# Clearing semaphores inside the next stage, and a wait for scatter-adds moved to the next stage's loads

## What was changed

The blocks of their own for the clears are gone. Each stage from the scan on clears, at the head of GpSimd's own program, the semaphores that were released before it and not cleared yet (a set keeps what has been cleared); the scan now also clears those of moe0. The wait for the last scatter-adds leaves the end of the MoE stage; SyncE waits for the same two counts ahead of the first load of the scan and of the tail. The tiles y, from which the scatter-adds read, are allocated once for the whole program, so that no later stage uses their place while a scatter-add still reads it.

```diff
--- before.py
+++ after.py
@@ -398,7 +398,7 @@
         w123 = [sb(f"w123{p}", [P, 3 * P]) for p in range(ring)]
         sil = [sb(f"sil{p}", [P, CAP]) for p in range(2)]
         h = [sb(f"h{p}", [P, CAP]) for p in range(2)]
-        y = [[sb(f"y{p}{k}", [P, P]) for k in range(2)] for p in range(2)]
+        y = moe.y
         shared_sil, shared_h = sb("shared_sil", [P, SEQ]), sb("shared_h", [P, SEQ])
 
         banks = [bank(f"bank{k}") for k in range(8)]
@@ -445,8 +445,12 @@
                     sp.dma_start(dst, src).then_inc(done, 16)
             wait_table(sp, rt)
 
+        stale = released_semaphores(nc, c)
+
         @block.gpsimd
         def _(pool):
+            for first, end in stale:
+                pool.sem_clear(range(first, end))
             if not routed:
                 route = RoutePool(pool, rt)
                 route.begin()
@@ -494,9 +498,6 @@
                     pool.indirect_dma_start(moe.sums[k][:, :],
                                             bass.IndirectOffsetOnAxis(ap=rows[:, e:e + 1], axis=0),
                                             y[r % 2][k][:, :], None, compute_op=ALU.add).then_inc(added[k], 16)
-            for k in range(CHAINS):
-                pool.wait_ge(added[k], n_pairs * 16)
-
         @block.vector
         def _(dve):
             row_links = Chain(dve, row_chain)
@@ -894,9 +895,13 @@
 
         block = ctx.enter_context(nc.Block())
 
+        stale = released_semaphores(nc, c)
+
         @block.sync
         def _(sp):
             route = RouteSync(sp, rt)
+            for k in range(CHAINS):
+                sp.wait_ge(before.added[k], E // CHAINS * 16)
 
             def load(b):
                 if b >= 2:
@@ -2294,20 +2303,17 @@
     return wt
 
 
-def clear_semaphores(nc):
-
-    used = sorted(int(n) for n in nc.released_uncleared_semaphores)
+def released_semaphores(nc, c):
+
+    used = sorted({int(n) for n in nc.released_uncleared_semaphores} - c.emptied)
+    c.emptied |= set(used)
     runs = []
     for n in used:
         if runs and runs[-1][1] == n:
             runs[-1][1] = n + 1
         else:
             runs.append([n, n + 1])
-    with nc.Block() as block:
-        @block.gpsimd
-        def _(pool):
-            for first, end in runs:
-                pool.sem_clear(range(first, end))
+    return runs
 
 
 def finish(nc, x, out, background):
@@ -2331,6 +2337,7 @@
             return ctx.enter_context(nc.semaphore(n))
 
         c = Bag()
+        c.emptied = set()
         x = sb("x", [P, NT, P], F32)
         for n, shape, dt in (
                 ("minus_half", [P, TILES], F32), ("eps", [P, 1], F32), ("eps_squashed", [P, 1], F32), ("ident", [P, P], F32), ("ones", [P, P], F32), ("upto", [P, P], F32),
@@ -2351,6 +2358,7 @@
         sums = [[dram(f"sums{k}_{j}", (T + CAP, P)) for j in range(CHAINS)] for k in range(2)]
         c.zeros = sb("zeros", [P, ZROWS * P])
         c.q_i = [sb(f"q_i{k}", [P, HM * P], I32) for k in range(3)]
+        expert_y = [[sb(f"expert_y{p}{k}", [P, P]) for k in range(2)] for p in range(2)]
         cleared = [sem(f"cleared{k}") for k in range(2)]
         ints_loaded = sem("ints_loaded")
         loads = Bag()
@@ -2376,7 +2384,7 @@
 
         def moe(k):
             m = Bag()
-            m.gathered, m.added = gathered[k], added[k]
+            m.gathered, m.added, m.y = gathered[k], added[k], expert_y
             m.x_loaded = loads.x_loaded if k == 0 else None
             m.gate_loaded, m.shared_loaded = loads.gate_loaded, loads.shared_loaded
             m.gate, m.bias, m.table, m.sums, m.w123 = c.gate_w, c.bias, tables[k], sums[k], d["w123"]
@@ -2410,11 +2418,9 @@
                 with ExitStack() as inner:
                     rt = router(1, layer, inner)
                     scan_and_route(nc, x, c, mamba, last, rt)
-                    clear_semaphores(nc)
                     moe_layer(nc, "moe1", x, c, layer, rt, True)
                 last = layer
             if what == "tail":
-                clear_semaphores(nc)
                 dense_tail(nc, x, c, att, ints_loaded, ints_done, last, out)
         finish(nc, x, None if layers[-1] == "tail" else out,
                [(cleared[0], zeros_done), (cleared[1], zeros_done), (ints_loaded, ints_done), (mamba.loaded, mamba.count),
```

## What the kernel has to compute

```python
x = u                                                    # (8, 512, 128) f32, T = 4096 tokens
x = x + 0.5 * moe(layernorm(x))                          # stage moe0
x = x + mamba2(layernorm(x))                             # the scan
x = x + 0.5 * moe(layernorm(x))                          # stage moe1, same weights
x = x + 0.5 * ffn(layernorm(x))                          # tail, int weights, hidden 384
x = x + linear_attention(layernorm(x))                   # tail, 16 heads of 8
x = x + 0.5 * ffn(layernorm(x))                          # tail

def moe(x):                                              # E = 64 experts, top 8 of 4 groups, CAP = 128 slots each
    topk_idx, topk_w = route(x)
    xe = gather tokens of each expert, in order, at most CAP
    ye = (silu(xe @ w1[e].T) * (xe @ w3[e].T)) @ w2[e].T
    out = segment_sum(ye * weight, token)                # every token gets the sum of its experts
    return out + shared_expert(x)
```

## Baseline

| | |
|---|---|
| time, median of 3 runs | 1235.86 us (1228.76 to 1236.25) |
| the profiled execution's own time | 1233.33 us |
| its span | 1231.5 us |
| mean clock granted to TensorE | 0.812 of full speed |
| busy: TensorE, VectorE, ScalarE, GpSimd | 66%, 53%, 33%, 58% of the span |
| scan begins, moe1 begins, tail begins | 314.4, 684.2, 913.4 us |

### One profiled run, no edit

The page is one execution under the profiler, slowest core; times in us unless marked ns, Lnnn a source line. Parts: engine busy times, 40 slices in busy tenths (PEclk is TensorE's granted clock), DMA queues, the critical chain, the costliest instruction groups (busy, mean ns, idle before and its releaser), DMA issues. The chain is left out here.

```text
span 1231.5 us, 14958 instructions
## 1 busy us (share of the span) xinstructions
PE 806.7 (66%) x4496; PEld 524.0 (43%) x4500; DVE 650.2 (53%) x2261; ACT 409.4 (33%) x922; POOL 708.7 (58%) x725
## 2 busy tenths in 40 slices
PE   3415556554478888887962465555507899999885
PEld 3303333332256665565651333233304455555443
DVE  5875444421446668758675553343212666666553
ACT  3411111111266775676641111111113333343321
POOL 4436888887145554654553378888843656565550
PEclk9999667655589898897975576666658999999998
DMA  7216545553100100000000244444331000000000
GB/s 240 58 43 161 106 99 103 111 111 56 53 18 1 27 26 26 1 27 18 9 16 20 61 82 83 84 78 79 71 73 34 18 1 27 26 9 9 9 9 18
DMA packets 84368, 64.70 MB, mean 53 GB/s; under 512 B 16960, under 2 KB 81344, under 8 KB 84288
## 3 DMA queue, kind: packets, MB, share of 16 engines
q1 hardware_dynamic: 59424, 42.69, 11.7%
q0 software_dynamic: 24576, 20.99, 11.1%
q10 hardware_dynamic: 288, 0.07, 0.0%
HBM read 38.09 MB, written 25.62 MB: 52 GB/s over the span
## 5 line engine op out<-in xcount | busy, mean ns | idle before, releaser
L494 POOL DMA_INDIRECT sums<-moe_y,moe_rows x128 | 209.0, 1633 | 47.1 <-issue 33.1
L477 POOL DMA_INDIRECT moe_xg<-table,moe_rows x128 | 128.1, 1001 | 61.0 <-issue 31.8
L630 PE MATMUL moe_bank<-ident,moe_xg 128*128 128x128 f32 x128 | 39.0, 401 | 122.9 <-DMA moe_xg<-table,moe_rows 122.9
L576 DVE TENSOR_TENSOR moe_h<-moe_bank,moe_sil 128x128 f32<-128x128 f32 x64 | 18.6, 291 | 176.6 <-ACT moe_sil L736 173.2
L705 ACT ACTIVATE moe_xgT<-moe_bank 128x256 f32<-128x256 f32 x64 | 24.5, 383 | 243.3 <-PE moe_bank L630 243.3
L1806 PE MATMUL tail_fill<-tail_f_xT,q_f 128*128 128x512 f32 x192 | 99.9, 638 | 6.5 <-ACT tail_f_xT L1959 6.5
L978 POOL TENSOR_TENSOR ssm_rms<-ssm_ms,minus_half 128x1 f32<-128x1 f32 x32 | 21.8, 681 | 101.6 <-DVE ssm_ms L1462 101.6
L583 DVE TENSOR_SCALAR moe_y<-moe_bank,moe_xg 128x128 f32<-128x128 f32 x128 | 40.4, 347 | 73.7 <-PE moe_bank L689 66.7
L630 PEld LDWEIGHTS moe_bank<-ident,moe_xg 128*128 128x128 f32 x128 | 17.1, 187 | 137.2 <-DMA moe_xg<-table,moe_rows 135.9
L2084 DVE SCALAR_TENSOR_TENSOR tail_f_h<-tail_fill,tail_f_sil 128x512 f32<-128x512 f32 x48 | 33.0, 688 | 79.9 <-PE tail_fill L1806 76.1
L669 PE MATMUL moe_bank<-moe_xgT,moe_w 128*64 128x128 f32 x512 | 58.8, 369 | 22.7 <-ACT moe_xgT L705 22.7
(11 more groups left out here) (268 smaller groups left out, 2130.0 us busy)
## 6 DMA issues: line engine op xcount, KB each, us to landing
moe_w<-in_w SPq DMA_DIRECT2D x64, 192.0 KB, 2.5
sums<-zeros SPq DMA_DIRECT2D x44, 192.0 KB, 2.7
table<-route_xn SPq DMA_DIRECT2D x16, 256.0 KB, 2.4
ssm_part<-sums SPq DMA_DIRECT2D x16, 256.0 KB, 3.4
tail_part<-sums SPq DMA_DIRECT2D x16, 256.0 KB, 3.4
table<-route_score SPq DMA_DIRECT2D x8, 256.0 KB, 2.5
moe_xg<-table,moe_rows POOLq DMA_INDIRECT x128, 2.7
sums<-moe_y,moe_rows POOLq DMA_INDIRECT x128, 3.3
```

The lines of the kernel that those rows point to most:

```text
L477: pool.indirect_dma_start(xg[p][k][:, :], None, moe.table[:, :], bass.IndirectOffsetOnAxis(ap=rows[:, e:e + 1], axis=0)).then_inc(gathered ...
L494: pool.indirect_dma_start(moe.sums[k][:, :], bass.IndirectOffsetOnAxis(ap=rows[:, e:e + 1], axis=0), y[r % 2][k][:, :], None, compute_op=A ...
L630: last = pe.transpose(gathered_up[:, k * P:(k + 1) * P], xg[p][k][:, 0:P], c.ident[:, :])
```

## Timing with the edit

Run time stayed within half a per cent, down by 0.43%.

| | before | after |
|---|---|---|
| time, median | 1234.72 us (1228.76 to 1238.66) | 1229.43 us (1223.44 to 1234.61) |
| ratio | | 0.9957, 95% interval 0.9944 to 0.9970: 5.3 us less (3.7 to 6.9) |
| profiled execution: time, span | 1233.33, 1231.5 us | 1232.14, 1230.2 us |
| mean granted clock | 0.812 | 0.815 |

A forecast was written before the change was run, and what follows sets the result against it. The prediction took the three borders between stages, where no engine computes, to lie on the path with their whole length. Drains 2.4 + clearing blocks 1.8 = about 4 us; 1235.86 - 4 = 1232 us, range 1225 to 1237.

The forecast's parts named there:

- Step 1: At the three borders between stages, where no engine computes, a microsecond saved is a microsecond of the whole span.
- Step 2: At both MoE borders GpSimd's drain starts right after the scatter-add's issue, covering the landing: 1.2 us each, 2.4 us together.
- Step 3: The two clearing blocks, ahead of moe1 and the tail, go: 0.85 and 0.95 us, 1.8 us together.
- Step 4: Clears of 0.30 to 0.76 us at the head of GpSimd's next stage cost nothing; it idles 6.87 us or more there.
- The way to the other side: Drain holds until the scatter is through, MoE borders gain nothing, TensorE's granted clock shifts a little against the change: 1238 us.

## Looking back

### Why the prediction was right, and which term was short

**The main cause.** The kernel became 5.3 us faster (3.7 to 6.9) because the three borders between stages became 5.77 us shorter. A border runs from the old stage's last scatter-add (at the scan's end from its last digits on ScalarE, 1.15 us) to SyncE's first load for the new stage, and apart from these digits hardly any engine computes in it. The parts are 1.91 us from moe0 to the scan, 0.97 from the scan to moe1 and 2.89 from moe1 to the tail. Of this 3.8 us belong to the moved waits and 2.0 to the clearing blocks. The time followed the borders when the parts were taken apart and when they were enlarged: the clears alone took 2.1 us off the borders and 2.0 off the time (0 to 4.0); fourteen more clearing blocks (eight instead of one at each of two borders) put 13.7 us on the borders and 10.7 on the time (7.2 to 14.2); the moved waits with eight clearing blocks at each of two borders had borders 10.0 us longer and a time 10.2 us longer (7.0 to 13.5).

**Step 1, a microsecond at a border is a microsecond of the span: right**, within what the medians resolve. It had been argued from the order of the stages; the enlarged borders show it. That the time fell within the range says less: 12 us are wide against a change of 5. Of the 2.6 us by which it lay below the forecast of 1232, 1.1 came from the starting point (1235.86 us from three runs, 1234.72 from twenty) and most of the rest from step 2.

**Step 2, the drain of GpSimd covers the landing of the last scatter-add: right, and mis-sized.** Before, the wait for the landing stood ahead of the drain and held it up by 1.97 us (from the scatter-add's end at 308.53 to the drain's start at 310.5); the drain then still took 3.64 us, with everything landed. After, it ended some 3.65 us after the scatter-add at both borders, and the landing passed within that time: the first load left less than 0.2 us after the release. So the drain's price is fixed here, and the two MoE borders got 1.9 and 1.8 us from it, the full wait. The prediction had named the two cases, fixed price (1.9 us) or a wait for the scatter-add (0), and took 1.2 between them; this term, 2.4 us instead of 3.8, is why its sum of 4 us is short of the 5.77 us of the borders. The trace of before could have decided it: a drain that waits for something of the scatter-add would hardly have needed 3.64 us more once that scatter-add had landed.

**Step 3, the two clearing blocks, 1.8 us: right.** Measured 0.97 us at moe1 and, from the tail's border with and without the block (4.99 and 3.94 us), 1.05. With eight in a row one came to 0.94 and 1.03. Of this 0.65 and 0.76 us were the clears themselves and about 0.3 the drain and the barrier, so most of this gain is the clears' own time, which now passes while GpSimd is idle.

**Step 4, the clears at the head of the next stage cost nothing: right.** GpSimd still sat idle for 6.74 us ahead of its first dependent operation in the scan (6.87 before), released by VectorE in both.

**The way to the other side, a drain that holds until the scatter-add is through and a clock that shifts against the change: the drain did not hold, and the clock shifted not in the median, but in single executions.** In the profiled execution after, the scan took 372.47 us instead of 367.42, with the granted clock at 0.57 instead of 1.00 from 604 to 616 us, where the same 16 matmuls took 3.65 us instead of 1.97; 4.72 us of it arose in one piece of the scan with the same 95 matmuls, 16.96 us instead of 12.24. That took back 5.05 of the 5.77 us in that trace. Two traces of one program, the one with the waits alone moved, had scans of 370.55 and 367.35 us, so it is no fixed cost of the change.

**What stays open.** With the waits alone moved the kernel took 1228.4 and 1230.6 us, with the whole change 1229.4 and 1229.6. The clearing blocks' 2 us between them are in the borders of every trace but do not stand out of these medians, and the first of them gained 7.0 us (5.6 to 8.6) from borders that were 3.8 shorter. The longer scans, with the clock at 0.57 to 0.59 from 604 to 616 us where the other traces have 1.00, appeared in three of the five traces with moved waits and in none of the four with the wait where it was; whether an earlier start of the scan makes them more frequent was not settled. Another layout of SBUF is not the reason: with the tiles y alone moved the ratio was 1.0004 (0.9990 to 1.0018).

### What to carry to other kernels

Look at a border between stages as a chain of its own: who arrives last, what it still waits for, and what each barrier costs. A wait for a DMA that only the next stage needs belongs ahead of that stage's load, not ahead of the drain and the barrier, and a block that holds only bookkeeping makes every engine wait for that bookkeeping and for a barrier: here 0.94 to 1.05 us, of which 0.65 to 0.76 were the clears. Ask of a drain whether its end is tied to the work before it or its own length is fixed: a row in which it starts after all that work has landed answers that before anything is built.

### What the runs showed of the hardware

- GpSimd's drain at the end of a block in which it issued indirect DMAs took 3.64 us (3636 to 3652 ns) where the last scatter-add had landed before it, and ended some 3.65 us after the end of the last scatter-add's record where the landing was still under way. At the end of the scan's block, where it issues none, its drain's record of 1233 ns from 682.4 us ended at 683.63, with its last operation ending at 683.52; in the clearing blocks it took 40 ns. What the 3.64 us consist of, and whether they grow with the number of scatter-adds, was not tried. The Trainium skill, "VectorE: DVE Perf Modes", section "The DRAIN you can't avoid", tells apart two other kinds, the flush after each VectorE operation and the drains that the runtime puts ahead of and behind a kernel, about 12 ns on all engines; the drains here are those of the program's own blocks, so no row here bears that figure out or speaks against it, and they go from 7 ns on SyncE to GpSimd's 3.64 us after a MoE stage.
- A clear of a range of semaphores on GpSimd took 0.30 to 0.76 us in the kernel before.
- The granted clock differed between executions by where in the scan it fell to the lower level: two traces of one program, with the waits alone moved, had scans of 370.55 and 367.35 us, and before and after differed by 5.05 us, about what the whole change gained.
